# Weight conversion spread over the steps, the low part of rotated keys and queries on GpSimd, and score maxima in two portions, in the grouped attention of a transformer layer

**Trace summary.** One profiled execution on the slowest core, in us unless ns is written; L12 is line 12 of the kernel. 1 busy time (PEld: TensorE's weight loads), 2 busy tenths in 40 slices (PEclk: granted clock), 3 DMA queues, 4 the chain that ended last, 5 costly groups with the idle time before them and its releaser, 6 DMA issues. The chain is left out here.

```text
span 1410.1 us, 25289 instructions
## 1 busy us (share of the span) xinstructions
PE 1278.8 (91%) x7593; PEld 1117.6 (79%) x7593; DVE 1098.5 (78%) x2302; ACT 801.3 (57%) x1864; POOL 650.8 (46%) x730
## 2 busy tenths in 40 slices
PE   3899989998899989997699999959999978999995
PEld 3698877887688868886478888859999967888885
DVE  7778877886688878884758887848878858889885
ACT  3677767776677767774443543437877744334331
POOL 2445545653455545561311176645555543444331
PEclk8899999999999999999899999989999999999998
DMA  5000000000098610002310154359999982223114
GB/s 184 20 16 1 1 27 16 1 1 22 1 398 291 191 44 1 1 1 79 104 38 1 57 176 146 118 172 345 343 342 345 338 283 82 72 78 94 59 53 135
DMA packets 109545, 164.83 MB, mean 117 GB/s; under 512 B 12000, under 2 KB 65664, under 8 KB 109440
## 3 DMA queue, kind: packets, MB, share of 16 engines
q1 hardware_dynamic: 100992, 144.66, 30.6%
q0 software_dynamic: 6144, 16.79, 3.6%
q10 hardware_dynamic: 2304, 2.10, 0.4%
HBM read 107.92 MB, written 68.55 MB: 125 GB/s over the span
## 5 line engine op out<-in xcount | busy, mean ns | idle before, releaser
L1406 POOL TENSOR_TENSOR gqa_prob<-gqa_prob,gqa_rinv 128x128 f32<-128x128 f32 (+3 forms) x260 | 213.6, 851 | 214.3 <-DVE gqa_rinv L1598 214.3
L964 POOL TENSOR_TENSOR lin_q<-lin_q,lin_rn 128x512 f32<-128x512 f32 x64 | 68.5, 1070 | 229.1 <-DVE lin_rn L1072 228.3
L1459 ACT ACTIVATE gqa_prob<-ps,gqa_nmax 128x128 f32<-128x128 f32 (+3 forms) x260 | 133.9, 528 | 66.8 <-DVE gqa_nmax L1570 66.8
L1399 POOL TENSOR_TENSOR gqa_t<-gqa_swap,sinr 128x512 f32<-128x512 f32 x80 | 103.9, 1300 | 74.5 <-ACT gqa_swap L1445 73.6
L1570 DVE CUSTOM_DVE_ANT_0 ps<-ps,mask 128x128 f32<-128x128 f32 (+3 forms) x260 | 119.5, 519 | 18.5 <-PE ps L114 18.2
L112 PE MATMUL ps<-gqa_k_hi,gqa_q_hi 128*128 128x128 f32 (+3 forms) x260 | 90.3, 347 | 25.0 <-DVE gqa_q_lo L1592 16.0
L112 PE MATMUL ps<-lin_w_hi,xT_hi 128*128 128x512 f32 x256 | 102.3, 400 | 9.1 <-PEq L1803 6.6
L1608 DVE TENSOR_TENSOR gqa_pT_lo<-ps,gqa_pT_hi 128x512 fp32r<-128x512 f32 (+1 forms) x198 | 106.0, 587 | 0.3 <-ACT gqa_pT_hi L1469 0.2
L114 PE MATMUL ps<-lin_w_hi,xT_lo 128*128 128x512 f32 x256 | 100.7, 393 | 0.0
L113 PE MATMUL ps<-lin_w_lo,xT_hi 128*128 128x512 f32 x256 | 100.6, 393 | 0.0
L1852 POOL TENSOR_TENSOR ex_wd_lo<-ex_fetched,ex_wd_hi 128x256 fp32r<-128x256 f32 x76 | 56.1, 738 | 96.1 <-ACT ex_wd_hi L1874 96.1
(11 more groups left out here) (287 smaller groups left out, 4290.1 us busy)
## 6 DMA issues: line engine op xcount, KB each, us to landing
ex_fetched<-expert_weights SPq DMA_DIRECT2D x79, 384.0 KB, 5.2
ex_rows<-expert_rows SPq DMA_DIRECT2D x80, 256.0 KB, 5.1
expert_out<-ex_y SPq DMA_DIRECT2D x76, 256.0 KB, 5.1
expert_rows<-cos_sin SPq DMA_DIRECT2D x36, 512.0 KB, 8.6
rt_area<-expert_rows SPq DMA_DIRECT2D x64, 128.0 KB, 2.1
expert_weights<-in_weg SPq DMA_DIRECT2D x32, 128.0 KB, 2.8
expert_weights<-in_weu SPq DMA_DIRECT2D x32, 128.0 KB, 2.8
expert_weights<-in_wed SPq DMA_DIRECT2D x32, 128.0 KB, 2.8
```

Of the source, the lines that this page charges most:

```text
L964: nc.gpsimd.tensor_tensor(at, at, rn[:, t, :].unsqueeze(2).to_broadcast([P, GH, LIN_D]), ALU.mult).then_inc(sig.qn_done, 1)
L1399: nc.gpsimd.tensor_tensor(t2[:, r % 2, :], swap[:, r % 2, :], sinr[:, batch * S:(batch + 1) * S], ALU.mult).then_inc(t2_done.sem, 1)
L1406: last = nc.gpsimd.tensor_tensor(at, at, rinv[:, n % 2, i:i + 1].to_broadcast([P, (i + 1) * P]), ALU.mult)
L1459: nc.scalar.activation(prob[:, n % 2, off[i]:off[i + 1]], score(n, i), ACT.Exp, bias=nmax[:, n % 2, i:i + 1], scale=-1.0, accum_out=rsum[: ...
```

**Old kernel.**

| What | Before |
|---|---|
| median of 3 runs | 1411.18 us (1408.62 to 1412.29) |
| the profiled execution | 1411.94 us, span 1410.1 us |
| TensorE matmul busy | 1278.8 us (91%) |
| VectorE busy | 1098.5 us (78%) |
| ScalarE busy | 801.3 us (57%) |
| GpSimd busy | 650.8 us (46%) |
| in the stretch 40 to 640 us, about the grouped attention | TensorE 561.07, VectorE 478.15, ScalarE 421.19, GpSimd 314.32 us of 600 |

**Task.**

```python
x = rmsnorm(hidden_states, ln1_w)
q = (x @ wq).reshape(B, S, HQ, D).transpose(0, 2, 1, 3)
k = (x @ wk).reshape(B, S, HKV, D).transpose(0, 2, 1, 3)
v = (x @ wv).reshape(B, S, HKV, D).transpose(0, 2, 1, 3)
...
q = q * cos + rotate_half(q) * sin
k = k * cos + rotate_half(k) * sin
...
scores = jnp.einsum('bhqd,bhkd->bhqk', q, k) / jnp.sqrt(jnp.float32(D))
scores = jnp.where(causal, scores, jnp.float32(-1000000000.0))
attn = jax.nn.softmax(scores, axis=-1)
o = jnp.einsum('bhqk,bhkd->bhqd', attn, v).transpose(0, 2, 1, 3).reshape(B, S, HQ * D)
x = resid + o @ wo
```

**Modification.** The low part of rotated keys and queries is computed by GpSimd in place of VectorE. VectorE and ScalarE handle the scores of a step in two portions, tiles 0 and 1, then tile 2; the cosine product stands ahead of the maxima, and the sum and the high part stand between the portions. The weights are converted a head at a time, in the steps that `PIECES` lists, ahead of their use, and those of the first key head (but one query head) ahead of the loop. The special orders for steps 0, 1, 2, 16, 17 and 18 are gone on every engine. The loop that issues the weight loads is written out, and the last wait ahead of the loads that pack the experts' weights is now for a conversion in step 16 of the second iteration.

```diff
@@ -1273,6 +1273,22 @@
         x2_ps, x2_added = steps("x2_ps", C, SETS, 1), steps("x2_added", C, SETS, 1)
+
+        FIRST = [("v", 0), ("k", 0), ("q", 0), ("q", 1), ("q", 2)]
+        PIECES = {0: [("q", 3)], 13: [("k", 0), ("q", 0)], 14: [("q", 1)], 15: [("q", 2)], 16: [("q", 3)], 20: [("v", 0)],
+                  29: [("k", 0), ("q", 0)], 30: [("q", 1)], 31: [("q", 2)]}
+        IN_TURN = sum(len(p) for p in PIECES.values())
+
+        def pieces(s):
+
+            at = sum(len(PIECES[p]) for p in PIECES if p < s)
+            return [(at + i, kind, h) for i, (kind, h) in enumerate(PIECES.get(s, []))]
+
+        def converted(g, kind, h, half):
+
+            order = FIRST + [p for s in sorted(PIECES) for p in PIECES[s]]
+            n = [i for i, p in enumerate(order) if p == (kind, h)][half]
+            return g * IN_TURN + (n + 1)
...
@@ -1295,12 +1311,6 @@
             x2 = [("x2", s // REP - 1)] if s % REP == REP - 1 else []
-            if s % HALF == 0:
-                return [("s", s - 1), ("o", s - 3)] + k + [("t", s - 2), ("q", s)]
-            if s % HALF == 1:
-                return [("q", s), ("o", s - 3), ("t", s - 2)] + v + [("s", s - 1)]
-            if s % HALF == 2:
-                return [("q", s), ("o", s - 3)] + v + [("s", s - 1), ("t", s - 2)]
...
@@ -1350,16 +1360,35 @@
             def _(sp):
-                with sp.Fori(0, HKV // 2) as g:
-                    for half in range(2):
-                        sp.wait_ge(*(w_lo.now(g, 3) if half else w_lo.before(g, 5)))
-                        for name, at, heads in (("wk", KV0, 1),) + ((("wv", WV0, 2),) if half == 0 else ()) + (("wq", 0, REP),):
-                            width = heads * D
-                            src = ins[name].rearrange("(c p) n -> p c n", p=P)[:, :, bass.ds((g * 2 + half) * (REP * D if name == "wq" else D), width)]
-                            sp.dma_start(raw[:, at:at + C * width].rearrange("p (c n) -> p c n", c=C), src).then_inc(raw_in, 16)
-                        sp.wait_ge(*(wo_lo.now(g, 1) if half else wo_lo.before(g, 2)))
-                        src = ins["wo"][bass.ds((g * 2 + half) * (REP * D), REP * D), :].rearrange("(h p) n -> p h n", p=P)
-                        sp.dma_start(rawo[:, :, :], src).then_inc(rawo_in, 16)
+                def take(kvh, names):
+                    for name in names:
+                        at, heads, first = {"k": (KV0, 1, kvh * D), "v": (WV0, 2, kvh * D), "q": (0, REP, kvh * REP * D)}[name]
+                        src = ins["w" + name].rearrange("(c p) n -> p c n", p=P)[:, :, first:first + heads * D]
+                        sp.dma_start(raw[:, at:at + C * heads * D].rearrange("p (c n) -> p c n", c=C), src).then_inc(raw_in, 16)
+
+                def take_wo(kvh):
+                    src = ins["wo"][kvh * (REP * D):(kvh + 1) * (REP * D), :].rearrange("(h p) n -> p h n", p=P)
+                    sp.dma_start(rawo[:, :, :], src).then_inc(rawo_in, 16)
+
+                take(0, "kvq")
+                take_wo(0)
+                for g in range(HKV // 2):
+                    more = g + 1 < HKV // 2
+                    sp.wait_ge(w_lo, converted(g, "q", 3, 0))
+                    take(2 * g + 1, "kq")
+                    if more:
+                        take(2 * g + 2, "v")
+                    else:
+                        sp.sem_inc(raw_in, 16)
+                    sp.wait_ge(*wo_lo.now(g, 1))
+                    take_wo(2 * g + 1)
+                    sp.wait_ge(w_lo, converted(g, "q", 3, 1))
+                    if more:
+                        take(2 * g + 2, "kq")
+                        sp.wait_ge(*wo_lo.now(g, 2))
+                        take_wo(2 * g + 2)
+                    else:
+                        sp.sem_inc(raw_in, 32)
...
@@ -1397,6 +1426,12 @@
                     nc.gpsimd.tensor_tensor(t2[:, r % 2, :], swap[:, r % 2, :], sinr[:, batch * S:(batch + 1) * S], ALU.mult).then_inc(t2_done.sem, 1)
+
+                def low(g, kind, n):
+                    r = rotation(kind, n)
+                    hi, lo = rotated(kind, n)
+                    pool.wait_ge(*rot_hi.of(g, r))
+                    nc.gpsimd.tensor_tensor(lo, rot[:, r % 2, :], hi.bitcast(F32), ALU.subtract).then_inc(rot_lo.sem, 1)
...
@@ -1410,31 +1445,34 @@
                             turn(g, "k", s // REP)
-                        if s % HALF == 0:
-                            normalise_rows(g, s - 1)
                         turn(g, "q", s)
-                        if s % HALF > 0:
-                            normalise_rows(g, s - 1)
+                        if s % REP == 0:
+                            low(g, "k", s // REP)
+                        low(g, "q", s)
+                        normalise_rows(g, s - 1)
                 normalise_rows(HKV // 2, -1)
 
             @block.scalar
             def _(act):
-                for st in (w_hi, wo_hi, swap_done, rot_hi, v_hi, exp_done, pT_hi, o_hi):
+                for st in (wo_hi, swap_done, rot_hi, v_hi, exp_done, pT_hi, o_hi):
                     st.start(act)
 
-                def weights(g, half):
-
-                    act.wait_ge(raw_in, g * 80 + (80 if half else 48))
-
-                    act.wait_ge(*(r_ps.now(g, NR // 2) if half else r_ps.before(g, NR)))
-                    for kind, heads, ln in (("k", 1, self.ln1),) + ((("v", 2, self.ln1),) if half == 0 else ()) + (("q", REP, self.ln1q),):
-                        for c in range(C):
-                            here = slice(columns(kind, c).start, columns(kind, c, heads - 1).stop)
-                            to, src = w[0][:, here], raw[:, here]
-                            if kind != "v":
-                                to, src = to.rearrange("p (h a j) -> p h a j", h=heads, a=2), src.rearrange("p (h j a) -> p h a j", h=heads, a=2)
-                            last = nc.scalar.activation(to, src, ACT.Copy, scale=ln[:, c:c + 1])
-                        last.then_inc(w_hi.sem, 1)
+                def weights(kind, h):
+                    ln = self.ln1q if kind == "q" else self.ln1
+                    for c in range(C):
+                        here = slice(columns(kind, c, h).start, columns(kind, c, h + (kind == "v")).stop)
+                        to, src = w[0][:, here], raw[:, here]
+                        if kind != "v":
+                            to, src = to.rearrange("p (a j) -> p a j", a=2), src.rearrange("p (j a) -> p a j", a=2)
+                        last = nc.scalar.activation(to, src, ACT.Copy, scale=ln[:, c:c + 1])
+                    last.then_inc(w_hi, 1)
+
+                def piece(g, s, kind, h):
+
+                    if s > 0:
+                        act.wait_ge(raw_in, g * 80 + (128 if s > HALF + REP else 96))
+                    act.wait_ge(*(v_ps.of(g, SETS - 1) if kind == "v" else r_ps.of(g, rotation("k", s // REP) if kind == "k" else rotation("q", (s - 1) // REP * REP + h))))
+                    weights(kind, h)
...
@@ -1450,10 +1488,12 @@
 
-                def exponents(g, n):
-
-                    act.wait_ge(*rinv_done.of(g, n - 2))
-                    for a, queries in enumerate(IN_TILE):
+                def exponents(g, n, tiles=(0, 1, 2)):
+
+                    if 0 in tiles:
+                        act.wait_ge(*rinv_done.of(g, n - 2))
+                    for a in tiles:
+                        queries = IN_TILE[a]
...
@@ -1472,37 +1512,25 @@
 
+                act.wait_ge(raw_in, 48)
+                for kind, h in FIRST:
+                    weights(kind, h)
                 with act.Fori(0, HKV // 2) as g:
                     for s in range(NS):
-                        if s % HALF == 0:
-                            weights(g, s // HALF)
-                            exponents(g, s - 1)
-                            high_out(g, s - 3)
+                        if s % REP == 0:
                             swap_halves(g, "k", s // REP)
-                            transposed(g, s - 2)
+                        swap_halves(g, "q", s)
+                        if values_at(s) is not None:
+                            values(g, values_at(s))
+                        exponents(g, s - 1, (0, 1))
+                        if s % REP == 0:
                             high(g, "k", s // REP)
-                            swap_halves(g, "q", s)
-                            high(g, "q", s)
-                        elif s % HALF == 1:
-                            swap_halves(g, "q", s)
-                            high_out(g, s - 3)
-                            transposed(g, s - 2)
-                            if s < HALF:
-                                values(g, values_at(s))
-                            exponents(g, s - 1)
-                            high(g, "q", s)
-                        else:
-                            if s % REP == 0:
-                                swap_halves(g, "k", s // REP)
-                            swap_halves(g, "q", s)
-                            if values_at(s) is not None:
```

(112 more changed lines are left out.)

**Outcome.** Change in run time: -0.76%.

| | before | after |
|---|---|---|
| median of 9 runs | 1412.29 us (1407.73 to 1415.32) | 1402.24 us (1394.72 to 1404.57) |
| ratio of after to before | | 0.9924, 95% interval 0.9900 to 0.9947 |
| span of the profiled execution | 1410.1 us | 1402.4 us |

The change makes the kernel about 11 us faster (1 - 0.9924 of 1412.3 us). The grouped attention alone ends 8.0 us earlier: its last addition into the layer's sum starts at 657.8 us before and at 649.9 us after, which is all of the 7.7 us between the two profiled spans.

A forecast was written before the change was run, and what follows sets the result against it. TensorE was taken to bound the grouped attention, with ScalarE the long chain in plain steps. The sum was 1411.2 - 8 + 5 - 3 = about 1405 us, 8 times in 10 between 1390 and 1419.

The forecast's parts named there:

- 8 us less at the turns: Grouped attention, two later weight turns: converting weights head by head in one order saves 8 of about 13 us.
- 2 us more in the other steps: Steady attention steps: 5 us lost to ScalarE's longer wait in some 8 steps, 3 us gained at the queries' low part.
- The turns' cost: Two later weight turns: TensorE idle 16.3 us in 85, less 3.5 us steady loss, so about 13 us.
- ScalarE's chain as the one that binds: Plain attention steps: cosines ahead of the first maximum add about 0.65 us idle; 5 us lost over some 8 steps.
- no earlier: Steady attention steps: the low part on GpSimd, after the high part and 1.3 us long, comes no earlier.
- 3 us of TensorE's 16.0 us of waits: TensorE's waits for the queries' low part: 3 us of 16.0 gone where VectorE is freed.
- The rival that I named: Longer ScalarE cycle and converted heads bind in half of 64 attention steps, 21 us: 1424 us; slower given 0.27.

**Why the prediction was right or wrong.**

The forecast was 1405 us and faster, and 1402.24 us was measured. Direction and range held, but that the sum was right is luck: two terms were both far too small, and their errors nearly cancel. I took 8 us less at the turns and 2 us more in the other steps; the runs show 33 us less by the new conversion of the weights, its start included, and about 20 us more by the low part on GpSimd.

**The gain is the new conversion of the weights.** With that alone (each head ahead of its use, one order in all steps; low part on VectorE, scores whole: "the spread alone" below) the kernel took 1380.83 us, 0.9765 of before. Spreading a turn over several steps is a part of it: with the heads of a turn gathered in the one step ahead of it, and all else as changed, the kernel took 1410.69 us against 1402.24, with the turns' groups of four steps 2 to 6 us longer. The rest holds with the heads gathered too: the start is then still 8.4 us shorter than before and the three turns together 11.3. How much of that is the uniform order, the conversion ahead of the loop, or being a step early was not measured, nor was the gathered form run with the low part on VectorE. Spread out, a head's conversion costs little, 0.8 to 1.1 us for all that fall in a group of four steps; a whole turn at once, in the turn's own step as before, or four heads in the step ahead, cost more.

**The turns' cost was mis-sized: 13 us taken, 25.7 us lost at the two counted, and more at those not counted.** I took idle time of TensorE in two hand-cut windows (325 to 380 and 480 to 510 us), less a steady loss of 4%. First, that 4% came from a stretch (205 to 325 us) which held the end of a turn; between the turns TensorE was idle only 1.3%. Second, the later window caught only 3.6 of the 6.7 us idle at its turn. Third, idle time is not lost time: cut at the additions into the layer's sum, which come every four steps, the groups with turns were 42.8, 51.6 and 43.2 us long for neighbours' 33.6, 35.5 and 33.6, a loss of 34.9 us, with TensorE idle 7.2, 12.8 and 6.7 us, together 26.7. The rest hides in "busy" at a granted clock of 0.96, 0.97 and 0.92 where the neighbours have 1.00. The first turn and the start (9.2 us with the spread alone) were left out of the sum altogether. Of the loss I took 8 us as won; the spread alone won 29.9 at the turns and gave 5.5 back in the other groups that carry conversions.

**The step that failed in the steady steps is ScalarE's chain as the one that binds.** I forecast that ScalarE would wait longer for the first maximum, as the cosines stand ahead of it. It did, 1.54 us for 1.01. But it costs nothing that can be measured: with the low part on VectorE and the portions kept, that wait stayed (86.7 us in total) and the kernel took 1381.97 us; with the portions undone and the low part on GpSimd the wait fell to 58.0 us and the kernel took 1399.42. The longest chain on one engine was not what bound the step.

**What costs is the low part on GpSimd, some 20 us of the 33 won.** Back on VectorE alone, the kernel went from 1402.24 to 1381.97 us (ratios 0.9924 and 0.9788); with whole scores the same (0.9914 and 0.9765). I had both lengths, 1.00 and 1.29 us, called the result "no earlier", as if that were harmless, and even took 3 us of TensorE's 16.0 us of waits for it as gone. They became 29.9 us. Nor was 1.00 us the length of VectorE's work: it is 0.69 us where GpSimd's normalising doesn't run across it, so the move nearly doubled the operation.

**How it costs is shown in the plain steps.** A query's scores wait for its low part, and behind those scores come the maxima and exponentials that ScalarE does ahead of the next query's high part, so that a late low part can come back a step later. From the end of the high part to that of the low part it takes 1.54 us in the changed kernel for 0.97 before, and at a key's step GpSimd makes two of them in a row. In four plain steps (253.8 to 288.7 us, granted clock 1.00, none of VectorE's operations longer than usual) TensorE was idle 2.0 us, and all of it waited for GpSimd's low part. With the low part back on VectorE the same steps took 33.8 us for 34.9, without that wait. TensorE's waits there, after, then with the low part on VectorE:

```profile
PE ps L112 <- POOL gqa_q_lo L1434: 2.0, 3, 1.2
...
PE ps L112 <- DVE gqa_pT_lo L1625: 0.9, 2, 0.5
```

The time does not simply follow this lateness. At 0.74 us, with the low part on VectorE and the portions kept, the kernel is no faster than at 1.00 with the spread alone (1381.97 and 1380.83 us). With VectorE's low part made 0.69 us later by a second subtraction, at 1.50 us, it took 1415.08, where the changed kernel with 1.54 took 1402.24; there VectorE's own program had grown too. So lateness without GpSimd's work can cost as much, but no run has it alone.

**GpSimd's work also holds VectorE's, but what that costs is not shown.** With the low part ahead of it, the normalising runs later in the step, over VectorE's conversion of weights. A low part of 128x128 weights (query columns) takes 565 ns on average in the changed kernel, 417 with only its low part back on VectorE, and 339 with the spread alone. In the changed kernel, two conversions in 1.01 us, the first held until GpSimd's operation ends at 175.47 us:

```profile
172.71 2.76 POOL L1441 TENSOR_TENSOR gqa_prob<-gqa_prob,gqa_rinv 128x128 f32<-128x128 f32 x4
...
174.87 1.01 DVE L1567 SCALAR_TENSOR_TENSOR gqa_w_lo<-gqa_raw,ln1q,gqa_w_hi 128x128 fp32r<-128x128 f32 x2
```

With the spread alone, the pair behind the end of the normalising (171.06 us):

```profile
167.85 3.21 POOL L1435 TENSOR_TENSOR gqa_prob<-gqa_prob,gqa_rinv 128x128 f32<-128x128 f32 x4 [2.58 <-DVE gqa_rinv L1614]
...
171.42 0.60 DVE L1557 SCALAR_TENSOR_TENSOR gqa_w_lo<-gqa_raw,ln1q,gqa_w_hi 128x128 fp32r<-128x128 f32 x2
```

The Trainium skill (SBUF — State Buffer, section "SBUF: two separate sides") calls the port pair that VectorE and GpSimd share "an **exclusive lock**, not a bandwidth split", taken by a VectorE operation with two SBUF inputs against a GpSimd operation that reads SBUF. These rows agree: the conversion has both inputs in SBUF and was held to the end of the other's operation, and VectorE's operations from PSUM kept their length. The holds do not set the time by themselves: with the scores whole and the low part on GpSimd the same conversions took 822 ns on average, and the kernel took 1399.42 us, no more than the changed one with 565.

**The clock may add to it.** The steps 28 to 31, which hold conversions, took 37.8 us in the first iteration, at a granted clock of 0.95, and 36.1 us in the second, at 1.00, and TensorE's busy time, 34.6 and 32.9 us, makes all of the difference; with the low part on VectorE they took 35.1 us both times, at 1.00. In the four steps ahead of that fall TensorE was idle 2.0 us, where it was 0.44 before. But another group of the changed kernel took 37.0 us at 0.95 (512 to 549 us) and 37.0 at 1.00 (216.8 to 253.8 us), so a lower clock was not paid everywhere. How the 20 us divide between lateness, collisions and clock stays open. Against the kernel with only the low part back on VectorE, the changed one is 0.6 to 1.1 us longer in a group of four steps without conversions, 1.0 and 2.7 in the two groups of steps 28 to 31, and its start, up to the first cut, is 2.8 us longer.

**The rival that I named**, that the longer ScalarE cycle costs 21 us and makes the kernel 1424 us, was the wrong mechanism as well. A loss of its size was there (21 us by the forecast, some 20 measured), but from another engine.

**What to carry to other kernels.**

Take the cost of a recurring disturbance from the distance between two equal events, one on either side of it, and compare it with the distance of undisturbed neighbours. Idle time in a window cut by hand misses what runs slower, and a baseline that overlaps the disturbance hides it.

Before work is moved to a freer but slower engine, ask whether its result stands in a loop from step to step. There its length counts, and how much of the engine is free says little. Here the low part, which scores wait for, is 20 us better on VectorE. And a duration read from a busy trace can hold a wait for another engine: look at what runs beside it before taking it as the cost. When a change has several parts, undo each alone: this one is 20 us slower than it would be without one of them. An experiment that gathers, delays or adds work moves other things too; compare it with the kernel that it was made from, group by group, before one cause is given all of its effect.

**What the runs showed of the hardware that was not expected.**

- A GpSimd subtraction for which no other engine waits cost 39 us (1420.92 against 1381.97 us, where the low part is on VectorE and GpSimd has no such work). Two things are seen: operations with two SBUF inputs hold each other (0.69 us became 0.96 and 1.25 us on average for VectorE's low parts of queries and keys, and GpSimd's own became 1.80 us for 1.29), and GpSimd's sine product, which the next high part needs, starts 0.91 us behind its input for 0.09. How they share the 39 us is not shown.
- VectorE's low part took 1.00 us in the kernel before and 0.69 us ahead of the normalising: the rest of the 1.00 us is the end of a GpSimd operation that was already running.
- The transfers that pack the experts' weights moved by about 100 us, into other groups, and cost nothing. With the spread alone three groups took 102.7 us with it and 102.7 us without:

```profile
211.30:314.00 102.70, 99.92 (x572) 84.94 (x570) 87.70 (x217) 77.38 (x198) 59.29 (x63) 1.00 0.02 6
...
494.70:597.40 102.70, 99.98 (x571) 84.96 (x571) 87.68 (x217) 77.37 (x198) 59.32 (x63) 1.00 0.71 237
```
